# A feed-forward layer's row-group borders: transposes in another bank, and a product's input taken block by block

**Trace summary.** One profiled execution on the slowest core, in us unless ns is written; L12 is line 12 of the kernel. 1 busy time (PEld: TensorE's weight loads), 2 busy tenths in 40 slices (PEclk: granted clock), 3 DMA queues, 4 the chain that ended last, 5 costly groups with the idle time before them and its releaser, 6 DMA issues.

```text
span 622.6 us, 17844 instructions
## 1 busy us (share of the span) xinstructions
PE 550.3 (88%) x7664; PEld 379.8 (61%) x7664; DVE 400.1 (64%) x769; ACT 313.7 (50%) x564; POOL 182.2 (29%) x336
## 2 busy tenths in 40 slices
PE   4699999999999999899898997996997677788993
PEld 2445555555555557677676775773676566566672
DVE  5697989999999652343535337347797504576674
ACT  2327888878888874556455444556203020125341
POOL 7001112454354430010000015228885362010201
PEclk9899999999999999999999997997997587559998
DMA  3778665473520000010000000032716300000011
GB/s 114 155 222 233 157 157 137 87 136 55 105 54 4 4 2 0 1 35 1 0 2 1 1 0 1 2 68 35 108 38 94 79 4 4 5 2 0 1 34 34
DMA packets 54052, 33.83 MB, mean 54 GB/s; under 512 B 38853, under 2 KB 45509, under 8 KB 53974
## 3 DMA queue, kind: packets, MB, share of 16 engines
q1 hardware_dynamic: 52982, 32.18, 23.7%
q10 hardware_dynamic: 992, 0.53, 0.4%
HBM read 20.83 MB, written 9.44 MB: 49 GB/s over the span
## 4 chain that ended last, share of the span: by engine, by line
PE 69%; DVE 11%; DMA 7%; ACT 6%; issue 4%; SPq 1%; POOL 1%; POOLq 0%; DVEq 0%; ACTq 0%
PE ps L1695 9%; PE ps L1680 8%; PE ps L1461 7%; PE ps L1463 6%; PE ps L1462 6%; PE ps L1795 6%; DMA qst<-shift_sb 4%; PE ps L1659 2%; PE ps L1827 2%; PE ps L1976 2%; PE ps L1977 2%; PE ps L1925 2%; ACT prob L653 2%; PE ps L1847 1%; PE ps L1537 1%
## 5 line engine op out<-in xcount | busy, mean ns | idle before, releaser
L1158 DVE TENSOR_REDUCE nmx<-ps 128x1 f32<-128x1024 f32 x128 | 154.1, 1218 | 17.0 <-PE ps L1660 15.6
L653 ACT ACTIVATE prob<-ps 128x512 f32<-128x512 f32 x256 | 137.5, 597 | 26.6 <-PE ps L1680 25.8
L1695 PE MATMUL ps<-prob,vp 128*32 128x128 f32 x2048 | 78.9, 278 | 0.0
L1680 PE MATMUL ps<-qst,kst 50*128 50x512 f32 x256 | 73.6, 492 | 4.6 <-ACT prob L653 3.4
L1695 PEld LDWEIGHTS ps<-prob,vp 128*32 128x32 f32 x2048 | 49.1, 109 | 39.7 <-ACT prob L653 22.5
L1031 DVE TENSOR_TENSOR h_lo<-hf,h_hi 128x512 fp32r<-128x512 f32 x48 | 33.1, 690 | 58.5 <-ACT h_hi L562 58.1
L1461 PE MATMUL ps<-h_hi,w_lo 128*128 128x512 f32 x144 | 59.4, 413 | 2.1 <-DVE h_lo L1031 1.8
L1462 PE MATMUL ps<-h_lo,w_hi 128*128 128x512 f32 x144 | 57.5, 399 | 0.0
L1463 PE MATMUL ps<-h_hi,w_hi 128*128 128x512 f32 x144 | 57.3, 398 | 0.0
L1659 PE MATMUL ps<-kst,qst 48*128 48x512 f32 x128 | 52.7, 413 | 2.5 <-DMA kst<-k_scratch 1.9
L1660 PE MATMUL ps<-kst,qst 48*128 48x512 f32 x128 | 51.4, 402 | 0.0
(11 more groups left out here) (242 smaller groups left out, 1097.5 us busy)
## 6 DMA issues: line engine op xcount, KB each, us to landing
qst<-q_scratch SPq DMA_DIRECT2D x31, 192.0 KB, 4.5
kst<-k_scratch SPq DMA_DIRECT2D x31, 192.0 KB, 4.9
w_raw<-L_ffn_h_w SPq DMA_DIRECT2D x8, 256.0 KB, 3.7
kd<-ka SPq DMA_DIRECT2D x8, 256.0 KB, 6.4
X<-L_attn_x SPq DMA_DIRECT2D x4, 256.0 KB, 5.3
qst<-shift_sb SPq DMA_DIRECT2D x64, 4.0 KB
q_scratch<-w_hi SPq DMA_DIRECT2D x2, 512.0 KB, 5.2
k_scratch<-w_lo SPq DMA_DIRECT2D x2, 512.0 KB, 3.1
```

The lines of the kernel that those rows point to most:

```text
L653: nc.scalar.activation(prob[:, n % PROBS, GT * (t % 2):GT * (t % 2) + GT], ps[:, RINGB + i % RING, :], ACT.Exp, scale=SCORE_SCALE).then_in ...
L1158: nc.vector.tensor_reduce(nmx[:, u % 2, j:j + 1], pair, AX.X, ALU.max, negate=True).then_inc(max_done, 1)
L1680: nc.tensor.matmul(ps[:, RINGB + i % RING, :], kst[r:r + 50, p, P * t:P * t + P], half_of(qst[r:r + 50, p, :], u % 2), start=True, stop=Tr ...
L1695: last = nc.tensor.matmul(ps[32 * j:32 * j + 32, PVB, P * half:P * half + P], vp[:, h, t, :], prob[:, n % PROBS, c:c + P], start=(t == 0), ...
```

**Old kernel.**

| | before |
|---|---|
| median of 3 runs (lowest to highest) | 621.52 us (618.57 to 623.06) |
| the profiled execution's own time | 624.37 us |
| its span in the profile | 622.6 us |
| mean granted TensorE clock | 0.928 of full |
| TensorE matmuls busy | 550.3 us, 88% of the span |
| VectorE busy | 400.1 us, 64% |
| ScalarE busy | 313.7 us, 50% |
| the chain that ended last, by engine | TensorE 69%, VectorE 11%, DMA 7%, ScalarE 6% |

**Task.**

```python
def _L0_ffn_ref(x, w1_w, w1_s, w2_w, w2_s, h1_w, h1_s, h2_w, h2_s, w3_w, w3_s):
    D_IN, D_HID = (128, 512)
    def _tlin(x, w, s):
        return jnp.einsum('bsi,oi->bso', x, w) * s
    h = jax.nn.silu(_tlin(x, w1_w, w1_s)) * _tlin(x, w2_w, w2_s)
    h = jax.nn.gelu(_tlin(h, h1_w, h1_s), approximate=False)
    h = jax.nn.gelu(_tlin(h, h2_w, h2_s), approximate=False)
    return _tlin(h, w3_w, w3_s)
...
x = _layernorm(x + _L0_ffn_ref(x, ...), axis=-1)
```

**Modification.** Three things are changed.

- The four transposes of a group's output go to bank 7 instead of bank 6, and VectorE's addition reads bank 7. Of the next group's up products only the fourth (bank 7) waits for that addition.
- The first hidden product goes block by block of its input: all four outputs take input block 0, then (from the second group on) the fourth up product is made, then all four outputs take block 1, and then each output takes blocks 2 and 3 and is complete. Before, each output took all four blocks before the next output began.
- VectorE's order in the groups after the first is matched to that: the addition, the low half of block 1, the third gating, the row statistics, the low half of block 2, the fourth gating, the low half of block 3. Before it was the addition, the third gating, the low half of block 1, the fourth gating, the low halves of blocks 2 and 3, the row statistics.

```diff
             def add_y(g):
                 dve.wait_ge(y2T_psum, g + 1)
                 x4 = X[:, 4 * g:4 * g + 4, :].rearrange("p n d -> p (n d)")
-                nc.vector.tensor_tensor(x4, x4, ps[:, 6, :], ALU.add).then_inc(y2_added, 1)
+                nc.vector.tensor_tensor(x4, x4, ps[:, 7, :], ALU.add).then_inc(y2_added, 1)
...
             for g in range(GROUPS):
                 rest(g, 0, 0)
-                if g >= 1:
+                if g == 0:
+                    gate_up(g, 2)
+                    rest(g, 0, 1)
+                    gate_up(g, 3)
+                    rest(g, 0, 2)
+                    rest(g, 0, 3)
+                    row_stats(3, stats1_ready, st6, mv)
+                else:
                     add_y(g - 1)
-                gate_up(g, 2)
-                rest(g, 0, 1)
-                gate_up(g, 3)
-                rest(g, 0, 2)
-                rest(g, 0, 3)
-                if g >= 1:
+                    rest(g, 0, 1)
+                    gate_up(g, 2)
                     dve.wait_ge(y2_added, g)
                     row_stats(g - 1, stats2_ready, st62, mv2)
-                if g == 0:
-                    row_stats(3, stats1_ready, st6, mv)
+                    rest(g, 0, 2)
+                    gate_up(g, 3)
+                    rest(g, 0, 3)
...
             def up(g, blocks):
                 for o in blocks:
-                    if g >= 1 and o >= 2:
+                    if g >= 1 and o == 3:
                         pe.wait_ge(y2_added, g)
                     product3(ps[:, 4 + o, :], weights(W2 + P * o, P), xT, True, True).then_inc(up_psum, 1)
 
-            def hidden2(g, layer, w0):
-
+            def hidden_block(g, layer, o, ks):
+
+                for k in ks:
+                    pe.wait_ge(lo2_ready, 12 * g + 4 * (layer - 1) + k + 1)
+                    last = product3(ps[:, 4 * (layer - 1) + o, :], weights((WH1, WH2)[layer - 1] + FH * k + P * o, P),
+                                   (h2_hi[:, layer - 1, k, :], h2_lo[:, layer - 1, k, :]), k == 0, k == FB - 1)
+                return last
+
+            def first_hidden(g):
+
+                pe.wait_ge(gate_silu, 4 * g + 4)
                 for o in range(FB):
-                    for k in range(FB):
-                        if o == 0:
-                            pe.wait_ge(lo2_ready, 12 * g + 4 * (layer - 1) + k + 1)
-                        last = product3(ps[:, 4 * (layer - 1) + o, :], weights(w0 + FH * k + P * o, P),
-                                       (h2_hi[:, layer - 1, k, :], h2_lo[:, layer - 1, k, :]), k == 0, k == FB - 1)
-                    last.then_inc(hid2_psum, 1)
-                    if layer == 2 and o == 0 and g + 1 < GROUPS:
+                    hidden_block(g, 1, o, (0,))
+                if g >= 1:
+                    up(g, (3,))
+                for o in range(FB):
+                    hidden_block(g, 1, o, (1,))
+                for o in range(FB):
+                    hidden_block(g, 1, o, (2, 3)).then_inc(hid2_psum, 1)
+
+            def second_hidden(g):
+                for o in range(FB):
+                    hidden_block(g, 2, o, range(FB)).then_inc(hid2_psum, 1)
+                    if o == 0 and g + 1 < GROUPS:
                         x1_transposes(g + 1)
...
             def y2_to_tokens(g):
                 pe.wait_ge(y2_scaled, g + 1)
                 for n in range(4):
-                    last = nc.tensor.transpose(ps[:, 6, P * n:P * n + P], y2_feat[:, P * n:P * n + P], ident[:])
+                    last = nc.tensor.transpose(ps[:, 7, P * n:P * n + P], y2_feat[:, P * n:P * n + P], ident[:])
                 last.then_inc(y2T_psum, 1)
...
             for g in range(GROUPS - 1):
-                hidden2(g, 1, WH1)
-                hidden2(g, 2, WH2)
+                first_hidden(g)
+                second_hidden(g)
                 gate(g + 1)
                 y_product(g)
                 up(g + 1, (0, 1))
                 y2_to_tokens(g)
-                up(g + 1, (2, 3))
-            hidden2(GROUPS - 1, 1, WH1)
-            hidden2(GROUPS - 1, 2, WH2)
+                up(g + 1, (2,))
+            first_hidden(GROUPS - 1)
+            second_hidden(GROUPS - 1)
```

More of the change, by code:

```diff
@@ L1483, in up @@
                 for o in blocks:
-                    if g >= 1 and o >= 2:
+                    if g >= 1 and o == 3:
                         pe.wait_ge(y2_added, g)
                     product3(ps[:, 4 + o, :], weights(W2 + P * o, P), xT, True, True).then_inc(up_psum, 1)
-            def hidden2(g, layer, w0):
-                for o in range(FB):
-                    for k in range(FB):
-                        if o == 0:
-                            pe.wait_ge(lo2_ready, 12 * g + 4 * (layer - 1) + k + 1)
-                        last = product3(ps[:, 4 * (layer - 1) + o, :], weights(w0 + FH * k + P * o, P),
-                                       (h2_hi[:, layer - 1, k, :], h2_lo[:, layer - 1, k, :]), k == 0, k == FB - 1)
-                    last.then_inc(hid2_psum, 1)
-                    if layer == 2 and o == 0 and g + 1 < GROUPS:
+            def hidden_block(g, layer, o, ks):
[6 more added lines that the diff above has]
+                pe.wait_ge(gate_silu, 4 * g + 4)
+                for o in range(FB):
+                    hidden_block(g, 1, o, (0,))
[9 more added lines that the diff above has]
+                    if o == 0 and g + 1 < GROUPS:
                         x1_transposes(g + 1)
-                    if layer == 2 and o == 0 and g + 1 == GROUPS:
+                    if o == 0 and g + 1 == GROUPS:
                         transposes(0)
```

**Predicted.** TensorE was taken to bound the stage, losing about 9.2 us at the borders and entry; 2.7 us stays, so 6.5 us is saved. 621.5 less 6.5 gives 615.0 us, range 612.0 to 618.5 us.

**Outcome.** Faster: a run takes 1.5% less time than it did.

| | before | after |
|---|---|---|
| median | 622.29 us (4 runs, 618.57 to 626.03) | 612.86 us (4 runs, 611.77 to 616.5) |
| ratio after / before | | 0.9852, 95% interval 0.9806 to 0.9897 |
| the profiled execution's own time | 624.37 us | 613.35 us |
| its span | 622.6 us | 611.6 us |
| mean granted TensorE clock | 0.928 | 0.932 |

The kernel became faster by 1.48%, which is 9.2 us of 622.29; by the interval, 6.4 to 12.1 us. Ratios here compare only runs within 1.5% of the fastest run of their kernel, while medians are over all runs. The prediction had 615.0 us and a range of 612.0 to 618.5 us.

The account below looks back on a forecast made before the run.

Parts of the forecast that it names:

- the third up product needs no wait: First border: with the transposes in bank 7, this product (0.70 us) starts right behind them, at 259.75, ending 1.76 us of standing.
- What stays: Standing left after the change: some 0.6 us at each of three borders and 0.9 us at group 0's entry, 2.7 us.
- the four products of block 0 then cover the addition and the later low halves: At the borders: four products of block 0 (2.8 us) cover the addition, block 1 and the third gating; later short waits go.
- the loss of a border: Matmuls missing at the three row-group borders against the full stretch's rate, worth 2.9, 2.4 and 2.4 us.
- that of the entry: Group 0's entry: 29 matmuls in 8 us where 35.4 would fit, a loss of 1.4 us.
- the full stretch: Between the borders TensorE streams without a gap, 115 matmuls in 26 us, 4.42 a microsecond.
- the 2.9 us of the first border: First border's loss, including the clock granted at 0.81 there, which may fall elsewhere instead.
- The way to slower that was named: First hidden product's outputs 1.4 us apart, second waits up to 1 us longer per group, clock falls each border; near 623 us.
- the saving carries through: Behind the layer: later stages start from its end, so the 6.5 us saving should reach the whole time.

Follow-up runs that it names:

- the second profile of the kernel before: No edit: the kernel before, unchanged, profiled once more; span 622.4 us, layer 135.0 us, rest 275.1 us.

**Why the prediction was right, and which terms were off.**

**The main cause.** TensorE bounds the feed-forward layer, and it stood at each border of two row groups for results of VectorE. The change fills these stands with products that were ready. In profiles without a fall of the clock in it the layer went from 135.0 to 127.0 us. By the marks of its row groups that is 7.9 us: 1.14 us at the entry of the first group and 2.25 us in each of the three periods from group to group (34.96 to 32.71 us). The whole kernel went from 622.29 to 612.86 us; the ratio of 0.9852 means 9.2 us, and its interval, 6.4 to 12.1 us, holds the layer's 7.9.

**Which part does it.** With the transposes in the other bank alone, each period was 1.21 us shorter and the kernel 0.9945 of before. With the block order alone, each was 1.02 us shorter, the entry 1.14 us, and the kernel 0.9912 of before. (At a border the fourth up product moves along with the block order; no run takes these two apart.) The sum is 7.8 us, the whole 7.9. VectorE's new order does nothing: with the old order put back into the changed kernel the periods were 32.69 to 32.72 us.

**That the third up product needs no wait.** The prediction said that with the transposes in bank 7 it starts right behind them. It started 0.36 us after they began, where before 2.35 us passed. (The prediction had placed it at the end of their records, 0.6 us after they began, and so had somewhat too little standing left behind it.) Its wait before had been for the reader of bank 6 to be done, not for data. The Trainium skill, page "PSUM — Partial Sum Buffer", section "PSUM bank collisions raise a hardware error", says that two engines must not touch one bank in the same partitions at once, and that the hardware does not arbitrate. No run here shows such a collision; what the runs show is that with the other bank this wait of 1.75 us is gone. The wait was that long because VectorE came to the addition late: in the second profile of the kernel before the transposes began at 258.26 us, and VectorE was busy with two gatings and the low half of block 0 from 257.83 to 259.95 us, the addition starting at 259.87. Whether an earlier addition alone would have done as much, no run tests.

**What stays.** The prediction left 0.4 to 0.6 us of standing at each border for the low half of block 0, and 0.9 us at the entry of the first group. The trace of the changed kernel shows 0.55 us of idle time at a border. Counted from start to start, as a loss has to be, the distance is 0.94 us where 0.23 is the rule. Two more distances are longer, the one behind the first matmul after the transposes (0.32 us) and the one behind the matmul that waited (0.31 us), so 0.9 us is lost at a border. At the entry the distance is 1.15 us, and 1.0 us is lost. That the four products of block 0 then cover the addition and the later low halves was right: four waits are left in the layer, one for each group.

**The term that was mis-sized.** The prediction took the loss of a border as 2.4 us without a fall of the clock and that of the entry as 1.4 us, by the count of matmuls in a window against the mean count of the full stretch, 4.42 a microsecond. Summed over the distances between starts that exceed 0.23 us, the kernel before lost 3.1 us at a border and 2.1 us at the entry. So the change took back 2.25 us a border where 2.4 less 0.6, 1.8 us, was forecast, and 1.14 us at the entry where 1.4 less 0.9, 0.5 us, was. The count erred in two ways: it includes matmuls that began before the window, and it takes short ones for whole ones. Of the 29 of the second border's window 28 start in it, and four of them are the transposes, which together take 0.36 us. The other 24 take 5.6 us, which leaves 3.0 of 9 us unused. Of the 29 of the entry's window 25 start in it (the four others are short ones of the attention that began before it) and take 5.8 us, which leaves 2.2 of 8. The mean of 4.42 is too high for the same reasons (one start in 0.233 us is 4.29 a microsecond), which hid 0.2 us of this. The three borders and the entry together were forecast 2.0 us too small (5.9 instead of 7.9 us).

**How close the number was, and why.** The forecast of 6.5 us saved was nearer than its terms without the clock, 5.9 us, because it also held 0.5 us for a fall of the clock that only one of three profiles of the kernel before has. The measured 612.86 us lies 2.1 us under the forecast and 0.9 us inside the range. Of the 9.2 us of the whole kernel 7.9 are explained; the other 1.3 us is less than what the interval leaves open.

**The clock.** The prediction counted the 2.9 us of the first border, clock fall included, as loss, and said that the fall may happen elsewhere instead. In the first profile eight matmuls behind that border started about 0.43 us apart instead of 0.23 (eight distances from 262.78 to 266.07 us, the first of them 0.31). The granted clock was 0.50 there, which is the lower of its two levels, 1.2 and 2.4 GHz, and 0.81 over the 9 us around it (window; busy time and instructions of PE, PEld, DVE, ACT, POOL; clock; DMA):

```profile
263.10:266.00 2.90, 2.90 (x8) 2.22 (x7) 2.81 (x6) 1.96 (x3) 0.00 (x0) 0.50 0.00 0
```

The period grew by 0.5 us only, though eight matmuls came up to 0.2 us later each than at full clock, since TensorE would otherwise have stood for low halves in that time. In the two later profiles of the same kernel, and in the run with the block order alone, TensorE stood for 1.75 us at each of nine borders and the clock fell at none of them. So the fall was no reliable part of the cost, and the gain that repeats is 7.9 us and not the 8.4 us of the first pair of profiles. The Trainium skill, page "TensorE: Matmul & The Clock Gate", Part 1, names the same two levels and says that TensorE's own recent activity switches between them. By that rule a stand can be followed by slow matmuls, and the trace agrees for one border of twelve with such a stand.

**The way to slower that was named.** It was that the outputs of the first hidden product now come closer together and ScalarE and VectorE fall behind, so that the second hidden product waits longer, and that the clock falls at every border. Neither happened: behind the first hidden product the start that waits comes 0.37 to 0.39 us after the one before it, in the changed kernel and in the kernel before alike. Two GELU passes (0.69 and 0.68 us) just fit in the 1.4 us between outputs.

**That the saving carries through.** The prediction took later stages to start from the layer's end and to stay as long as they were. The runs can't refute that and show it only roughly: the rest of the span took 272.2 to 275.1 us in three profiles of the kernel before and 270.2 and 276.6 us in two of the changed one. The 11.0 us between the first two spans are 8.4 us of layer and 2.6 us of everything else. Part of that is a stretch of the last feed-forward layer, 43.43 us long in all three profiles of the kernel before and 42.2 to 42.3 us in both of the changed one. Its first matmuls ran at a granted clock of 0.50 in the first profile before and of 1.00 in the changed kernel's first. But the run with VectorE's old order, with the same short layer ahead, took 43.41 us there. Over eight profiles this stretch was long where its mean granted clock was 0.89 to 0.92 and short where it was 0.94 to 0.96. Whether the moved waits have a part in it stays open.

**What to carry to other kernels.**

Where the bounding engine takes its instructions in a written order, look for what stands behind each wait that doesn't need it: here a product waited only because its output shared a bank with another engine's input, and a sum over four input blocks waited for the last block although all four outputs could have used the first. Taking a product block by block of its input gives the producer four products of time for each block, at the price that all outputs finish late and close together, so check that the next stage can take them at that pace. To size such losses, sum the distances between starts by kind of matmul; do not count starts in a window when short ones are among them, and do not go by busy time. Here the records gave 6.83 us of 9 as busy at the second border, where by the distances between starts only 5.9 us was used. The Trainium skill warns of this measure too (page "Perfetto Trace Analysis", section "Identifying the Most-Contended Engine"): it is a bad one since matmuls are pipelined, and the trace agrees.

**What the runs showed of the hardware.**

In this kernel on one core the feed-forward layer's row groups repeat within 0.03 us from profile to profile where the clock stays up, while the part behind the layer moved by 6.4 us between two profiles of the same program. A part that is so steady can be judged from one or two profiles where whole times need many runs.

After a wait for VectorE TensorE's first matmul is followed by the second after 0.31 to 0.34 us and not 0.23 us, at full clock, in the feed-forward layer of every trace here. So each stand cost about 0.1 us more than its length.

An idle time of 1.75 us was followed by the lower clock at one border of twelve, with no difference in the instructions. An idle time of 1.97 us at the start of the last feed-forward layer was followed by matmuls 0.43 us apart at a granted clock of 0.50 in the first profile of the kernel before, and by matmuls 0.23 us apart in the first profile of the changed one.
